# Reordering the start of the attentions in a decoder kernel: a later first turn of the maxima, an earlier second one, and four-wide stacks

## The edit

- `turn_maxima` of an attention's first group comes behind the eighth score (`i == 7`), not the sixth, in the four unmasked attentions; that of the second group comes ahead of the second pair, and ScalarE copies its rows one exponential earlier.
- In the lead of these attentions the same number of warming matmuls (2 with causal or ALiBi, else 3) stands ahead of each score from the fourth to the ninth; before, it was 0 or 2 from the seventh on.
- In the last attention the 16 stacks were made in passes of 4, 2, 4, 2, 2 and 2; now they are made in four passes of 4, with new banks and a new order of ScalarE's copies. Three of the passes of before stood inside the lead and between the first two pairs; now one stands in the lead.
- `stack_by_part` warms bank 0, not bank 7.

```diff
 def of_both_halves(a):
-    keys = [("K", a + 1, i, (0, 1, 2, 3)[i], "S") for i in range(4)]
-    return (of_context(a, (1,)) + keys[0:2] + queries_of(a) + keys[2:4]
-            + [("Q", a + 1, i, (5, 6, 6, 7)[i], "S") for i in range(4)])
+    return (of_context(a, (1,)) + [("K", a + 1, i, i, "S") for i in range(4)] + [("Q", a, i, (5, 6, 7, 2)[i], "S") for i in range(4)]
+            + [("Q", a + 1, i, (2, 3, 5, 6)[i], "S") for i in range(4)])
...
+SECOND_KEYS = (38, 36, 37, 39)
...
-                keep_warm(pe, warm, 7)
+                keep_warm(pe, warm, 0)
...
-                if SLOTS[slot][1] not in (1, 3) or SLOTS[slot][4] == "V":
+                if slot in SECOND_KEYS:
+                    order.append(SECOND_KEYS[slot - 36])
+                elif SLOTS[slot][1] not in (1, 3) or SLOTS[slot][4] == "V":
...
-            bank = 7 if i < 6 and count > HEADS else TURNED_BANKS[0]
+            bank = 7 if i < 8 and count > HEADS else TURNED_BANKS[0]
             wait_for_copies_out(pe, bank, slot)
-            keep_warm(pe, (2 if long else 3) if i < 6 else 0 if long else 2, bank)
+            keep_warm(pe, 2 if long else 3, bank)
...
                 scores(pe, first + i, first, causal, alibi, masked)
-                if i == 5:
+                if i == (5 if masked else 7):
                     wait_for_copies_out(pe, 7, slot)
                     turn_maxima(pe, group)
-                if i in (2, 4) and slot < slots:
-                    stack(pe, slot, slot + 1)
-                    slot += 2
+                if i == 4 and slot < slots:
+                    stack(pe, slot, slot + 1, slot + 2, slot + 3)
+                    slot += 4
...
                 if j == 0:
                     wait_for_copies_out(pe, TURNED_BANKS[2], slot)
-                    if slot < slots:
-                        stack(pe, slot, slot + 1)
-                        slot += 2
...
-                if j >= 1 and not masked:
+                if not masked:
                     turn_ahead(pe, group, j, groups)
                 pair(pe, first + 4 * j + 2, first, end, causal, alibi, masked)
-                if j == 0:
-                    wait_for_copies_out(pe, 7, slot)
-                if j == 0 or masked:
+                if masked:
                     turn_ahead(pe, group, j, groups)
...
                 exponentials(act, n, scale, causal)
-                for _ in range(2 if i == 1 else 0):
-                    if slot < slots:
-                        copy_stack(act, slot)
-                        slot += 1
-                if i % 4 == (2 if masked or i < 4 else 1) and i + 7 < count and i != 1:
+                if i % 4 == (2 if masked else 1) and i + 7 < count:
                     copy_rows(act, n // 4 + 1)
...
                 pe.wait_ge(keys_split, 12)
-                stack(pe, 36, 37)
+                stack(pe, 36, 37, 38, 39)
...
-                wait_for_copies_out(pe, 7, 42)
-                stack_by_part(pe, range(38, 42), 4, 3)
-                keep_warm(pe, 6, 7)
+                wait_for_copies_out(pe, 0, 40)
+                stack_by_part(pe, range(40, 44), 4, 3)
+                keep_warm(pe, 6, 0)
                 pe.wait_ge(queries_copied_in, 6)
-                heads_on_tensor(pe, 64, 32, 5, 42, 48)
+                heads_on_tensor(pe, 64, 32, 5, 44, 48)
...
-                for slot in range(34, 42):
+                for slot in (34, 35) + SECOND_KEYS + (40, 41, 42, 43):
                     copy_stack(act, slot)
-                heads_on_scalar(act, 64, 32, ROOT_HD, 42, 48)
+                heads_on_scalar(act, 64, 32, ROOT_HD, 44, 48)
```

## The computation

```python
# attentions 0 to 3: causal, plain, masked, with ALiBi offsets
attn = softmax((q @ k.T) * scale + bias_or_mask, axis=-1)   # per head, 256 x 256
out = (attn @ v) @ Wo
# the last one, "L3_xattn": heads 64..79 are attn1, heads 80..95 attn2
attn1 = softmax(einsum('bhqd,bhkd->bhqk', q1, k1) * SCALE)
attn2 = softmax(einsum('bhqd,bhkd->bhqk', q2, k2) * SCALE)
diff_attn = attn1 - (lambda_1 - lambda_2 + 0.1) * attn2
x = rmsnorm(einsum('bhqk,bhkd->bhqd', diff_attn, v1)) * norm_w
x = x @ proj_w.T + proj_b
```

## Where the time went without the edit

| | |
|---|---|
| time, median of 3 runs | 366.05 us (365.71 to 368.87) |
| profiled execution, its own time | 367.18 us |
| its slowest core's span (core 0) | 365.5 us |
| the other cores' spans | 360.4 to 362.7 us |
| busy, share of the span | TensorE 90%, weight loads 62%, ScalarE 48%, VectorE 45%, GpSimd 11% |
| chain that ended last | TensorE 74%, VectorE 8%, ScalarE 7%, issue 7% |
| granted TensorE clock, whole span | core 0: 0.976; others 0.986 to 0.995 |
| granted clock, 320 to 330 us | core 0: 0.83; cores 1 to 5: 1.00 |
| granted clock, 135 to 270 us | core 0: 0.96; cores 1 to 5: 0.99 or 1.00 |
| leads of the attentions start at | 44.8 us (causal), 111.4 (plain), 274.9 (ALiBi), 308.5 (32 heads) |

### Its profile

One profiled execution on the slowest core, in us unless ns is written; L12 is line 12 of the kernel. 1 busy time (PEld: TensorE's weight loads), 2 busy tenths in 40 slices (PEclk: granted clock), 3 DMA queues, 4 the chain that ended last, 5 costly groups with the idle time before them and its releaser, 6 DMA issues.

```text
span 365.5 us, 8652 instructions; the slowest of 8 cores (360.4 to 365.5 us)
## 1 busy us (share of the span) xinstructions
PE 328.7 (90%) x2830; PEld 225.9 (62%) x2830; DVE 164.5 (45%) x425; ACT 173.9 (48%) x405; POOL 38.9 (11%) x114
## 2 busy tenths in 40 slices
PE   0979889989998897999998889999998999899986
PEld 0666556667663464667776777877764565445665
DVE  0423283165527534772144231434438424778423
ACT  1475546264414735353466223216115746678542
POOL 0541010042110110000001000000010021101000
PEclk9998999999999999999899999879999999989999
DMA  6999990000000000000000000000000000000000
GB/s 143 327 315 221 338 288 14 0 4 0 2 0 3 2 1 2 2 2 3 0 1 2 0 2 1 2 2 0 1 2 4 2 2 0 3 3 2 3 2 14
DMA packets 4633, 15.62 MB, mean 43 GB/s; under 512 B 651, under 2 KB 2603, under 8 KB 3952
## 3 DMA queue, kind: packets, MB, share of 16 engines
q1 hardware_dynamic: 4592, 15.08, 14.1%
HBM read 14.95 MB, written 0.13 MB: 41 GB/s over the span
## 4 chain that ended last, share of the span: by engine, by line
PE 74%; DVE 8%; ACT 7%; issue 7%; DMA 2%; POOL 0%; DVEq 0%; ACTq 0%; SPq 0%; POOLq 0%
PE banks L394 10%; PE banks L806 6%; PE banks L695 5%; PE banks L493 3%; PE banks L606 3%; PE banks L399 2%; PE banks L688 2%; PE banks L1136 2%; PE banks L406 2%; PE banks L1189 2%; PE banks L722 2%; PE banks L1203 2%; DVE maxima L1036 2%; PE banks L672 2%; PE banks L871 2%
## 5 line engine op out<-in xcount | busy, mean ns | idle before, releaser
L394 PE MATMUL banks<-constants 128*128 128x256 bf16 x557 | 78.4, 283 | 0.0
L394 PEld LDWEIGHTS banks<-constants 128*128 128x128 bf16 x557 | 54.6, 102 | 18.1 <-issue 6.3
L981 ACT ACTIVATE arena<-banks 128x512 f32<-128x512 f32 x76 | 42.1, 595 | 27.2 <-PE banks L722 22.0
L1036 DVE TENSOR_REDUCE maxima<-banks 128x2 f32<-128x512 f32 x73 | 47.3, 688 | 15.5 <-PE banks L606 10.9
L606 PE MATMUL banks<-key_stacks,query_stacks 64*128 64x256 bf16 x192 | 34.2, 271 | 1.0 <-ACT key_stacks L575 0.6
L695 PE MATMUL banks<-query_stacks,key_stacks 64*128 64x256 bf16 x192 | 30.0, 269 | 4.1 <-ACT maxima_as_rows L963 3.1
L806 PE MATMUL banks<-arena,values_and_ones 128*32 128x256 f32 (+1 forms) x304 | 23.1, 388 | 0.1
L402 ACT ACTIVATE squared_tokens<-banks 128x256 f32<-128x256 f32 x13 | 5.0, 384 | 37.4 <-PE banks L399 37.4
L695 PEld LDWEIGHTS banks<-query_stacks,key_stacks 64*128 64x128 bf16 x192 | 14.1, 94 | 13.5 <-issue 12.1
L1044 POOL TENSOR_TENSOR maxima<-maxima 128x8 f32<-128x8 f32 x48 | 9.6, 199 | 103.3 <-DVE maxima L1036 76.1
L722 PE MATMUL banks<-maxima_as_rows,minus_selectors 64*128 64x512 bf16 x64 | 19.6, 387 | 0.0
(11 more groups left out here) (553 smaller groups left out, 633.8 us busy)
## 6 DMA issues: line engine op xcount, KB each, us to landing
weights<-in_w SPq DMA_DIRECT2D x2, 1378.0 KB, 28.6
weights<-in_w SPq DMA_DIRECT2D x1, 1636.0 KB, 20.3
weights<-in_w SPq DMA_DIRECT2D x1, 1635.5 KB, 14.4
alibi_offsets<-in_offsets SPq DMA_DIRECT2D x2, 512.0 KB
weights<-in_w SPq DMA_DIRECT2D x1, 962.0 KB, 26.2
weights<-in_w SPq DMA_DIRECT2D x1, 961.5 KB, 23.8
key_selectors<-in_kselect SPq DMA_DIRECT2D x1, 768.0 KB, 8.5
query_selectors<-in_qselect SPq DMA_DIRECT2D x1, 768.0 KB, 9.0
```

Source lines behind the costliest of these rows:

```text
L394: nc.tensor.matmul(PS[:, bank, 0:T], ONES16[:, 0:128], ONES16[:, 0:T], start=True, stop=True)
L981: nc.scalar.activation(PT[:, n % 8, :], turned_bank(n), ACT.Exp, scale=scale).then_inc(heads_raised, 1)
L1036: last = nc.vector.tensor_reduce(top, source.rearrange("p (q k) -> p q k", q=TT), AX.X, ALU.max)
```

## Timing with the edit

The edit saved 1.3% of the run time.

The changed kernel took 361.77 us (median of 4 runs, 360.43 to 364.3), the kernel before 367.15 us in the 4 runs beside them. The ratio is 0.9874 (95% interval 0.9834 to 0.9914): 1.3% faster, or about 4.6 us of 367. The spans of the profiled execution, over the eight cores, were 360.4 to 365.5 us before and 356.5 to 358.7 us after.

What follows compares the result with a forecast made beforehand. TensorE, busy for 90% of the span, was taken to wait on a chain of engines where each unmasked attention starts. Gains of 1.8 + 1.1 + 0.3 = 3.2 us off 366.05 gave 362.9 us, range 360.6 to 366.0.

Steps and rivals of the forecast that it cites:

- three pieces: Forecast gains of 1.8 us in the last attention, 1.1 us in the plain one, 0.3 us in causal and ALiBi together.
- The waits of the second group: In the last attention, the second group's turn stalls TensorE 0.87 us and its row copy 0.79 us; an earlier turn allows overlap.
- The first turn's 0.82 us in the plain attention: Early turn holds TensorE 0.82 us; behind the eighth score its data should be ready; about 1.1 us after added warming.
- The last attention gains 1.8 us net: Earlier second turn and fewer stack passes in the 32-head attention, credited about 1.8 us, not the summed 3 us.
- The late start: Ahead of the last attention, the first queries' stack waits for two more key copies; bank 0 late by some 0.7 us.
- ScalarE's longer row of copies: Ahead of the last attention, ScalarE's 2.10 us for five key copies grows by two of 0.5 us.
- its discount: In the last attention, about 1.8 us credited instead of 3 us, because ScalarE's exponentials pace the body.
- 2 x 0.85: In the last attention, five stack passes become three, saving two passes of 0.85 us each.
- The causal and the ALiBi attention gain 0.3 us together: In these two attentions, the second turn's gain offsets the longer lead with added warming matmuls, 0.3 us together.
- little of 1.7 us: Clock of 0.83 from 320 to 330 us behind the last attention's stalls; its end wins up to 1.7 us, little counted.
- The slower side (367.5 us): Causal and ALiBi leads 0.7 us longer each, late query stack 0.7 us, slow clock elsewhere 2 us, gains swallowed by ScalarE.

## Review

### Why the prediction was right

The main cause of the measured 1.3% is that the two turns of the maxima, moved together, keep TensorE, VectorE and ScalarE supplied at the start of four attentions. A stage here runs from an attention's first maxima reduction to its last exponential. With the new stacks alone, the four unmasked attentions' stages and the stretch ahead of the last one summed to 103.9 us; with both turns moved as well, and the warming matmuls as before, to 99.8 us: 4.1 us less. The stacks themselves gave 0.9 us and the warming matmuls that came with the change took 1.9 us back. Sum 4.1 + 0.9 - 1.9 = 3.1 us at full clock. The forecast took 3.2 us off 366.05 us and said 362.9 us (360.6 to 366.0); 361.77 us was measured, beside 367.15 us of the kernel before. That the sum met the stages within 0.1 us is partly luck: of its three pieces one was 0.6 us too high and two were 0.1 and 0.4 us too low. Of the 4.6 us measured, the 1.5 us beyond the stages were not in the sum. The pieces in turn:

1. **The waits of the second group, 0.87 us for GpSimd and 0.79 us for the row copy in the 32-head attention, would go by the earlier turn.** Both went: the third pair now waits for nothing, and all pairs together wait 0.4 us, not 4.1. But the earlier turn took away only the second. With the new stacks alone and both turns as before, the 0.87 us was gone and the 0.79 us stood. With the second turn alone put back behind the second pair the kernel took 0.998 of the time before, and again only the 0.79 us was back.
2. **The first turn's 0.82 us in the plain attention would go, worth 1.1 us.** The size came out and its make-up did not: the stage fell by 1.2 us, and with the first turn alone put back behind the sixth score it grew by 1.0 us, but with the second turn alone put back it grew by 0.7 us as well, a share that the forecast did not give this attention. What the forecast did not see is that the two moves help each other. With the early first turn, the second turn ahead of the second pair waits 0.50 us for GpSimd, as the scores of the second group are late. From the changed kernel, putting back the first turn alone costs 2.0 us and the second alone 3.2 us, 5.2 us together, though the two moves gained 4.1 us over the kernel with the stacks alone. That comparison takes the added warming matmuls to cost the same 1.9 us in each kernel, which was not run.
3. **The last attention gains 1.8 us net.** Too high: its stage fell by 2.15 us, but it began 0.93 us later, so 1.2 us net. The late start was named, at 0.7 us. Its cause is the one that was named: with the first three warming matmuls sent to a bank whose copy ends earlier, the stretch was back at 14.03 us from 14.95. ScalarE's longer row of copies costs nothing by itself. Before its discount the forecast gave this attention 3 us; its own terms, 0.87 + 0.79 + 2 x 0.85 - 0.7, add up to 2.7 us. (The stack passes went from six to four, not from five to three; two fewer either way.) The discount, for ScalarE's exponentials, was a guess, and no run separates it.
4. **The causal and the ALiBi attention gain 0.3 us together.** They gained 0.66 us (0.20 and 0.46). The step was a difference of two terms. The price of the added warming matmuls was about right: without them these stages were 0.87 and 0.58 us shorter still, 1.45 us together, where the forecast put 0.7 us on each. The gain from the turns, 2.1 us before that price, was the term that was too small. The six matmuls stand ahead of the seventh to ninth score, and the first pair of the causal attention started 5.6 us behind the first maxima with them and 4.5 us without.
5. **The clock: little of 1.7 us.** The forecast meant the fall right behind the stalls of the last attention. In the profile of the kernel before two of eight cores had it, and the stage took 35.4 us on these, not 34.1; in the changed kernel none had it. But with the 0.79 us wait put back none had it either, so the wait alone does not bring it. Over the timed runs fewer cores lose clock: 2 of 32 with a mean of 0.981 or less, beside 47 of 112 before, and the time is that of the slowest core. A dearer fall comes behind the masked attention. In the kernel before one core had a short fall there and a longer one around 235 us, and came to the ALiBi attention 105.7 us behind the masked one; cores without a fall there took 102.5 us. No core of the changed kernel had the longer one, and its slowest took 103.6 us; one core had a short fall around 235 us, which cost about 0.2 us. Whether it is the removed stalls or the earlier arrival that did this stays open. For the arrival: the same schedule sent 0.9 us later through work alone, with no stall added, had the long fall on three of eight cores again and a slowest core 1.75 us later. Against a full proof: only 9 of its 56 cores stood at 0.981 or less, and the kernel without the added warming matmuls, which arrives 0.9 us earlier still, had 7 of 24. The kernels that arrive as late as the one before (124.2 to 124.7 us from the causal attention's first maxima to the masked one's last exponential, where the changed kernel took 123.0) had more, 13 of 40 with the first turn put back, 31 of 72 with the second and 32 of 56 with the stacks alone, but they have its stalls too.
6. **The slower side (367.5 us)** did not happen. Its parts did: the late stack cost 0.93 us and the warmed leads 1.9 us, but the gains against them, 5.9 us, were twice as large.

### What to carry to other kernels

Where an engine asks for a result that comes through two others, look for the last point at which asking later costs nothing and the first at which asking earlier finds it ready; and move neighbouring requests together, since a late supplier behind the first moves the wait to the second. Matmuls that only keep the clock up are work: see that they wait for no buffer that real work does not need, and that none stands ahead of a score that the next engine is already waiting for. What they give back in clock was not settled here, so time a kernel without them before taking them out. On eight cores, compare stage by stage on cores at full clock before reading a ratio: changes of 1 us were plain in the records and did not show in the timed ratios.

### What the runs showed of the hardware

In these profiles a core's granted clock falls to half (1.2 GHz, not 2.4) at only a few places of the program, and what follows goes with the place. Over the 64 cores of eight profiles, 34 had a fall that began 2.9 to 4.3 us behind the last exponential of the masked attention. Where it began 3.8 us behind or later (12 cores), a longer one always followed some 61 us after it, and the stretch from that attention to the ALiBi one took 105.4 to 105.7 us. On cores without a fall just behind the masked attention it took 102.3 to 102.8 us, but for two cores with a fall of 6.8 us some 64 us behind it, which took 104.3 us. Where the fall began 3.56 us behind or earlier (18 cores), none followed, and the stretch took 103.4 to 103.7 us. Of the four cores in between, two had the second fall. The changed kernel's four falls began 2.9 to 3.4 us behind, the kernel before's three 3.5 to 3.9 us behind. TensorE was busy on the cores with a fall in both kernels (9.5 to 9.7 of 10 us from 168 to 178 us). A fall of 10.2 us in the lead of the plain attention, on six cores of four of the experiments' kernels, cost the most of any single one: with the stacks alone the stage took 21.8 us there, not 19.1. The Trainium skill says in TensorE: Matmul & The Clock Gate, Part 1, that the window in which the chip judges the engine's activity runs freely and does not start anew with a kernel; that cores with the same program fall at different moments, and that some do not fall, agrees with it.
